# A sampled convolution beside a state-space scan: the residual row added by TensorE and copied out by ScalarE, dt's sum placed between two scans, another order at the scans' end

### What does this kernel compute?

```python
# layer 0, per image
off = einsum('nchw,oc->nohw', gn(x), w_grid) + b_grid        # where each of 9 taps samples
sampled = bilinear_sample(gn(x), base + off)                 # 4 corners per tap
x = x + conv(sampled, w_conv, stride=3)                      # <- the sum that is moved
# layer 1, four directions k over L = 128*128 positions, 128 channels, 16 states
dt = softplus(dts + dt_b)                                    # relu(z) + ln(1 + exp(-|z|))  <- dt's sum
h  = h * exp(dt * A) + (dt * u) * B                          # scan over L
y  = sum_n(h * C) + D * u
x = x + vss(y, gate, ...) + ...
```

### What does the change do?

The residual row is added by one more matmul with the identity, at the end of the convolution's group in PSUM, and ScalarE copies the result to `f_xrow` (`keep_row`, pair 3 of a chunk); VectorE's `add_x` is gone. `finish_dt` moves ahead of the second scan of pair 5, and `dt_u` stays behind that scan. At the end of the scans the last two rows' work is put in another order, ahead of and around the last sums and `keep_y`, on TensorE and ScalarE. In the next stage the first loads of gate and old output are issued ahead of the two loads of the new image. `apart` is a wait followed by a semaphore increment.

```diff
--- before.py
+++ after.py
@@ -1128,10 +1128,14 @@
                 def conv_taps(x, third):
                     if third == 0:
                         wait(pe, "row_ready", x.g)
+                    if third == THIRDS - 1:
+                        apart(pe, f"xin_loaded{x.slot}", 16 * x.half)
                     wait(pe, "samples_ready", THIRDS * x.g + third + 1)
                     for tap in range(third * PART, (third + 1) * PART):
                         last = pe.matmul(pcv[0:C, 0:W], wc[:, tap * C:(tap + 1) * C], smp[:, tap, :],
-                                         start=(tap == 0), stop=(tap == TAPS - 1))
+                                         start=(tap == 0), stop=False)
+                    if third == THIRDS - 1:
+                        last = pe.matmul(pcv[0:C, 0:W], ident[0:C, 0:C], xrow[:, x.slot, :], start=False, stop=True)
                     last.then_inc(s["conv_steps"], 1)
 
                 def fill(x, p):
@@ -1183,15 +1187,19 @@
                 if fills:
                     pe.wait_ge(s["wc_loaded"], 16)
                 chunks(pe, body)
+                if fills:
+                    conv_taps(END.ahead(-1), 1)
+                    transpose_taps(END.ahead(-1), 2)
                 for p in range(PAIRS - LAG, PAIRS):
                     add_up(END, p)
                 if fills:
-                    conv_taps(END.ahead(-1), 1)
-                    transpose_taps(END.ahead(-1), 2)
                     conv_taps(END.ahead(-1), 2)
-                    for third in range(THIRDS):
-                        transpose_taps(END, third)
-                        conv_taps(END, third)
+                    transpose_taps(END, 0)
+                    transpose_taps(END, 1)
+                    conv_taps(END, 0)
+                    transpose_taps(END, 2)
+                    conv_taps(END, 1)
+                    conv_taps(END, 2)
 
             @block.scalar
             def _(act):
@@ -1271,8 +1279,14 @@
                                    ptr[:, 0:PART * P].rearrange("p (t x) -> p t x", x=P), ACT.Copy)\
                         .then_inc(s["samples_ready"], 1)
 
+                def keep_row(x):
+                    wait(act, "conv_steps", THIRDS * (x.g + 1))
+                    act.activation(xrow[:, x.slot, :], pcv[0:C, 0:W], ACT.Copy).then_inc(s["row_ready"], 1)
+
                 def fill(x, p):
                     one, two = x.ahead(-1), x.ahead(-2)
+                    if p == 3 and two.there:
+                        keep_row(two)
                     if one.there:
                         weigh(one, 4 * p if p < 6 else 24 + 6 * (p - 6), 4 * p + 4 if p < 6 else 30 + 6 * (p - 6))
                     if p == 1 and two.there:
@@ -1315,12 +1329,18 @@
                 keep_dt(one)
                 decays(one, 0)
                 chunks(act, body)
+                if fills:
+                    take_samples(END.ahead(-1), 2)
+                    weigh(END, 0, 4 * PART)
+                    weigh(END, 4 * PART, 8 * PART)
+                    take_samples(END, 0)
                 keep_y(END)
                 if fills:
-                    take_samples(END.ahead(-1), 2)
-                    for third in range(THIRDS):
-                        weigh(END, 4 * PART * third, 4 * PART * (third + 1))
-                        take_samples(END, third)
+                    weigh(END, 8 * PART, 12 * PART)
+                    keep_row(END.ahead(-1))
+                    take_samples(END, 1)
+                    take_samples(END, 2)
+                    keep_row(END)
 
             @block.vector
             def _(dve):
@@ -1356,12 +1376,6 @@
                     dve.tensor_tensor(pair, pair, dtu[:, x.slot:x.slot + 1, :].to_broadcast([P, 2, N]), ALU.mult)\
                         .then_inc(s["dbu_ready"], 1)
 
-                def add_x(x):
-                    wait(dve, "conv_steps", THIRDS * (x.g + 1))
-                    wait(dve, f"xin_loaded{x.slot}", 16 * x.half)
-                    dve.tensor_tensor(xrow[:, x.slot, :], pcv[0:C, 0:W], xrow[:, x.slot, :], ALU.add)\
-                        .then_inc(s["row_ready"], 1)
-
                 def body(x):
                     before, coming = x.ahead(-1), x.ahead(1)
                     for p in range(PAIRS):
@@ -1370,21 +1384,15 @@
                             mul_b(x, p + 1)
                         elif coming.there:
                             mul_b(coming, 0)
+                        if coming.there and p == 5:
+                            finish_dt(coming)
                         scan(x, 2 * p + 1)
                         if coming.there and p == 5:
-                            finish_dt(coming)
                             dt_u(coming)
-                        if fills and p == 3:
-                            if x.ahead(-2).there:
-                                add_x(x.ahead(-2))
-
                 finish_dt(Chunk(0, 0, 0))
                 dt_u(Chunk(0, 0, 0))
                 mul_b(Chunk(0, 0, 0), 0)
                 chunks(dve, body)
-                if fills:
-                    add_x(END.ahead(-1))
-                    add_x(END)
 
             @block.gpsimd
             def _(pool):
@@ -1667,11 +1675,11 @@
                 for dst, src in ((cst, io["onorm"]), (avg, io["gn_avg"]), (wo, io["wo"])):
                     sp.dma_start(dst[:, :], src).then_inc(s["cst_loaded"], 16)
                 load_cols(0)
+                load_gate(0)
+                load_old(0)
                 x1 = io["x1"][nxt].rearrange("c (y x) -> c y x", x=W)
                 sp.dma_start(xp[0:C, 1:HR + 2, 1:W + 1], x1[:, 0:HR + 1, :]).then_inc(s["x_loaded"], 16)
                 sp.dma_start(xp[C:P, 0:HR + 1, 1:W + 1], x1[:, HR - 1:H, :]).then_inc(s["x_loaded"], 16)
-                load_gate(0)
-                load_old(0)
                 for dst, src in ((wb, io["wb"]), (avg2, io["grp_avg"]), (ccst, io["cst"])):
                     sp.dma_start(dst[:, :], src).then_inc(s["conv_cst_loaded"], 16)
                 for i in range(TURNS):
```

### What did one profiled run look like?

The page is one execution under the profiler, slowest core; times in us unless marked ns, Lnnn a source line. Parts: engine busy times, 40 slices in busy tenths (PEclk is TensorE's granted clock), DMA queues, the critical chain, the costliest instruction groups (busy, mean ns, idle before and its releaser), DMA issues. The chain is left out here.

```text
span 37280.8 us, 604898 instructions
## 1 busy us (share of the span) xinstructions
PE 26827.3 (72%) x138408; PEld 18013.1 (48%) x138408; DVE 33504.4 (90%) x32167; ACT 26940.1 (72%) x64788; POOL 28472.4 (76%) x17524
## 2 busy tenths in 40 slices
PE   4567777777767777677776777767777777776666
PEld 3345553555535555355544555445554455534443
DVE  2289997999969999799987999799997999979999
ACT  1168885788848888488875888668885888845555
POOL 6569993899929999299974999569993899936665
PEclk7789998889988899889988999888998899987777
DMA  4356664666646666466654666556664666644444
GB/s 120 90 173 198 203 204 136 197 199 204 203 139 193 200 204 198 141 195 202 204 184 153 197 202 204 157 178 197 203 203 137 196 200 204 204 125 152 159 161 154
DMA packets 3067310, 6684.52 MB, mean 179 GB/s; under 512 B 645626, under 2 KB 1424348, under 8 KB 3058532
## 3 DMA queue, kind: packets, MB, share of 16 engines
q1 hardware_dynamic: 2624228, 5467.96, 44.3%
q0 software_dynamic: 442368, 1208.55, 12.1%
HBM read 6049.07 MB, written 625.80 MB: 179 GB/s over the span
## 5 line engine op out<-in xcount | busy, mean ns | idle before, releaser
L1409 POOL TENSOR_TENSOR f_hc<-f_hs,f_hc 128x1024 f32<-128x1024 f32 x8192 | 19410.1, 2369 | 2154.5 <-DVE f_hs L1345 2029.2
L1345 DVE TENSOR_TENSOR_SCAN f_hs<-f_da,f_hs,f_pb 128x512 f32<-128x512 f32 x15872 | 19578.7, 1266 | 0.0
L1243 ACT ACTIVATE f_da<-f_dt,aneg 128x512 f32<-128x512 f32 x16384 | 10901.5, 713 | 3374.0 <-DVE f_hs L1345 3331.2
L1092 PE MATMUL f_pb<-f_parts,sel 96*128 96x512 bf16 x16384 | 6690.7, 426 | 7686.2 <-DVE f_hs L1345 7594.1
L1356 DVE TENSOR_TENSOR f_pb<-f_pb,f_dtu 128x1024 f32<-128x1024 f32 x8192 | 9907.8, 1209 | 92.5 <-PE f_pb L1092 86.8
L1103 PE MATMUL f_py<-ident,f_hc 128*128 128x128 f32 x65536 | 9849.6, 300 | 24.2 <-POOL f_hc L1409 24.1
L1397 POOL DMA_INDIRECT f_g<-table,f_now x8064 | 7906.5, 980 | 2276.1 <-issue 1305.0
L1103 PEld LDWEIGHTS f_py<-ident,f_hc 128*128 128x128 f32 x65536 | 8887.1, 157 | 914.2 <-issue 371.7
L1262 ACT ACTIVATE f_g<-f_g,f_wrow 128x64 f32<-128x64 f32 x32256 | 8386.4, 335 | 0.0
L1092 PEld LDWEIGHTS f_pb<-f_parts,sel 96*128 96x128 bf16 x16384 | 1612.8, 100 | 11819.4 <-DVE f_hs L1345 10916.5
L1133 PE MATMUL f_pcv<-f_smp,f_wc 128*64 128x128 f32 x16128 | 2797.3, 319 | 33.4 <-ACT f_smp L1270 32.8
(11 more groups left out here) (196 smaller groups left out, 20920.8 us busy)
## 6 DMA issues: line engine op xcount, KB each, us to landing
f_hc<-crows SPq DMA_DIRECT2D x8192, 512.0 KB, 3.6
ysum<-f_ybuf SPq DMA_DIRECT2D x1024, 256.0 KB, 4.1
f_ybuf<-ysum SPq DMA_DIRECT2D x768, 256.0 KB, 4.0
f_g<-table,f_now POOLq DMA_INDIRECT x8064
table<-a_rows SPq DMA_DIRECT2D x32, 2112.0 KB, 15.5
gatebuf<-e_gate SPq DMA_DIRECT2D x256, 256.0 KB, 2.1
h_sm<-ysum SPq DMA_DIRECT2D x224, 256.0 KB, 3.1
h_gate<-gatebuf SPq DMA_DIRECT2D x224, 256.0 KB, 3.1
```

Of the source, the lines that this page charges most:

```text
L1092: last = pe.matmul(pb[:, 2 * (p % 2) + j, :], sel[:, n:n + 1].to_broadcast([96, P]), parts[:, x.slot, :], start=True, stop=True)
L1243: act.activation(da[:, n % 4, :], dt[:, x.slot, :], ACT.Exp, scale=keep["aneg"][:, x.k * DST + n:x.k * DST + n + 1])\
L1345: dve.tensor_tensor_scan(turn(hs[:, n, :], x), turn(da[:, at, :], x), turn(pb[:, at, :], x), 0.0 if begins else hs[:, n, last_col:last_col ...
L1409: pool.tensor_tensor(hc[:, p, :], hs[:, 2 * p:2 * p + 2, :].rearrange("p a b -> p (a b)"), hc[:, p, :], ALU.mult).then_inc(s["hc_ready"], 1)
```

### How long did it take before?

| | |
|---|---|
| time, median of 3 | 37264.26 us (37263.23 to 37276.26) |
| profiled execution | 37282.6 us, span 37280.8 us |
| busy, share of the span | PE 72%, PE weight load 48%, VectorE 90%, ScalarE 72%, GpSimd 76% |
| mean granted clock of TensorE | 0.866 of full speed |
| scans, VectorE (15872 with a carry) | 19578.7 us, 1266 ns each |
| product with C, GpSimd (8192) | 19410.1 us, 2369 ns each |
| gathers beside the scans, GpSimd (8064) | 7906.5 us, 980 ns each |

### Did it help?

Run time went down by 0.93%.

The changed kernel takes 36909.33 us (median of 5, 36907.4 to 36962.64), the kernel before 37268.28 us beside it: a ratio of 0.9907, 95% interval 0.9893 to 0.992, about 359 us less. The profiled execution took 36909.33 us with a span of 36907.5 us, 373 us under the profiled span of before, whose execution was 14 us longer than the median of its kernel.

A forecast was written before the change was run, and what follows sets the result against it. VectorE set the pace, and GpSimd's 29.48 us a chunk would become the limit. Savings of 206 + 72 + 38 + 56 = 372 us gave 36892 us; with a little for new waits, 36910 us, range 36800 to 37090.

The forecast's parts named there:

- The gain in the filled scans: Scans beside layer 0: 0.46 us a chunk in two slower turns, 0.16 in two faster, 448 chunks each: 206 and 72 us.
- GpSimd's floor: Scans beside layer 0: GpSimd repeats every 29.48 us back to back, so a chunk cannot get shorter than that.
- The added matmul and copy land on engines with waits to spare.: The added matmul and ScalarE's copy: nothing was counted for their cost.
- The end of the scans: Last row of 7 filled scan stages: ScalarE weighs two thirds while GpSimd works, saving 8 us each, 56 us in all.
- The last image: 128 chunks without filling, GpSimd not near its limit: the gap alone gives 0.3 us each, about 38 us.
- The order of the next stage's loads: Other order of loads: put at nothing, as the same bytes are still wanted.
- allowance of 18 us for new waits: Whole kernel: a little allowed for new small waits, between the summed 36892 us and the predicted 36910 us.
- The way to the other side: Matmul and copy delay B or decays; VectorE waits 1 us in 896 chunks, about 37800 us; slower had chance 0.04.

### Why was the prediction right?

**The reason, first.** In the scans beside layer 0 VectorE set the pace before the change and GpSimd after it. The change takes 0.18 us (the residual add, start to start) and 0.35 to 0.48 us (dt's sum away from its reader) off VectorE's chunk of 30 us. That would leave it at 29.35 us in the first two turns and 28.98 us in the last two, by the sum of its own median steps in the trace. But GpSimd needs 29.48 us for 9 gathers and 8 products, and the chunks came out at 29.46, 29.49, 29.47 and 29.50 us. Two runs show it: one product of GpSimd cut to half in each filled chunk took 256 us off the changed kernel (36909 to 36653 us) and 3 us off the kernel before (37268 to 37265 us). TensorE's granted clock is no rival cause: it was 0.866 before the change and 0.881 after it, but only 0.865 to 0.871 in the changed kernel with GpSimd's work cut, which was 256 us faster still.

**The gain in the filled scans.** The prediction took one chunk of 29.94 us and one of 29.64 us as those of the two slower and the two faster turns, set 29.48 as what both would come to, and had 206 + 72 = 278 us. Measured by GpSimd's clock (first scan to its last product) a filled stage became 37.5 us shorter, 7 times 262 us. The mechanism held, GpSimd's floor included; the split was less exact. VectorE's chunks became 0.51 and 0.62 us shorter in the two slower turns, where 0.46 was forecast, and 0.09 and 0.18 us in the two faster ones, where 0.16 was; the second turn took 30.12 us before, more than the one read for both. Of the two savings, the add was put at 0.26 us, its duration, and is worth 0.18 from start to start, and dt's sum was put too low (see the last image below). The gain in the faster turns is small only because of the floor: with dt's sum put back alone the kernel took 219 us more, with the add put back alone 17, with both 299. VectorE is not slowed to 29.48 us at once. In most images its turn 0 ran at 29.41 to 29.43 us while GpSimd's ran at 29.52, so its lead grew. Later it was level with GpSimd, because TensorE, whose in-order queue stands at a sum that needs GpSimd's product (1424 us of such waits, 24 before), handed it B late.

**"The added matmul and copy land on engines with waits to spare."** Right inside the chunks: with GpSimd's work cut, and the matmul and the copy in place, VectorE's chunk was 29.03 and 29.01 us in turns 2 and 3, beside the 28.98 of its own steps. Not right at the stage's end. There the last row's first convolution had to wait until the row before it was copied out, and that copy stands behind 12 weighings on ScalarE. Timeline of the kernel after:

```profile
10348.49 2.96 ACT L1270 ACTIVATE f_g<-f_g,f_wrow 128x64 f32<-128x64 f32 x12
...
10351.35 0.26 ACT L1284 ACTIVATE f_xrow<-f_pcv 64x128 f32<-64x128 f32 x1
...
10351.67 0.87 PE L1135 MATMUL f_pcv<-f_smp,f_wc 128*64 128x128 f32 x6 [2.56 <-ACT f_xrow L1284]
...
10356.77 0.27 ACT L1284 ACTIVATE f_xrow<-f_pcv 64x128 f32<-64x128 f32 x1 [2.73 <-PE f_pcv L1138]
```

With the add back on VectorE, and no matmul or copy, the last row came 1.5 us sooner behind GpSimd's last product, and the next image's first scan 1.2 us sooner: some 8 us for 7 ends. The filled scans, by GpSimd's clock, cost 30 us more, so that kernel lost only about 20 us in all (17 us between the medians).

**The end of the scans.** The prediction gave the new order 8 us for each of 7 ends, 56 us. Counted from the last scan it is only 3.2 us, 22 in all. Yet the last scan is the wrong mark in a stage that GpSimd paces: GpSimd's last product starts 3.3 us behind it before and 7.4 us after. That last product in the second image is this row in the kernel before,

```profile
10431.27 2.36 POOL L1409 TENSOR_TENSOR f_hc<-f_hs,f_hc 128x1024 f32<-128x1024 f32 x1
```

and this one in the kernel after:

```profile
10342.13 2.35 POOL L1417 TENSOR_TENSOR f_hc<-f_hs,f_hc 128x1024 f32<-128x1024 f32 x1
```

From there to the last row it is 22.2 us before (to 10453.47) and 14.6 us after (to 10356.77), 7.6 us less; the mean of the 7 ends is 21.7 and 15.4, 6.3 us less. To the next image's first scan it is 3.2 + 4.1 = 7.3 us less, 51 us in all. With both savings on VectorE undone, where GpSimd's last product starts 3.2 us behind the last scan as before, the new order at the ends and of the loads alone gave 65 us.

**The last image, the term that was mis-sized.** It has no filling and no floor, so the whole of dt's sum counts. The prediction gave it 0.3 us a chunk, 38 us; it measured 56 us, 0.44 a chunk, and with dt's sum alone put back this image's scans took 3814.6 us again, as before the change. The row showed a gap of 0.26 us, but what a dependent operation costs is not the idle time alone. From the start of the sum to the start of what follows it was 0.92 to 1.03 us when dt*u followed and 0.60 us when a scan did, so 0.32 to 0.43 us, and dt*u itself, strided or plain, gained another 0.03 us. The same undersized term did little harm in the filled turns, where the floor cuts most of it off.

**The order of the next stage's loads** was put at nothing and is close to it: VectorE's first product with the gate came 12 us behind its first reduction there instead of 30, but from that reduction to the next image's scans it took 621.7 us before and 620.8 after, the mean of six images. About 1 us each is in the 51 us above.

**The sum.** 262 + 51 + 56 and 5 us ahead of the first scan are 374 us of the profiled spans; the terms foresaw 278 + 56 + 38 = 372 before an allowance of 18 us for new waits. That the total fits so closely owes something to chance: the last image's 18 us too little made up for 16 and 5 us too much elsewhere, and against the medians, 359 us apart, the allowance fitted.

**The way to the other side** asked for 1 us of new waiting on VectorE in each of 896 chunks. Its waits for B grew by 193 us in the whole run, 0.2 us a chunk, and cutting half of one product in each chunk on GpSimd took 174 of them away again.

### What carries over to other kernels?

Before a busy engine is relieved, measure the start-to-start period of the next one in the same loop: that period, and not the work removed, bounds the gain, and the part of it that each of several savings gets depends on which comes first. Here the saving below the floor showed as waits for a third engine, whose in-order queue serves both others, so follow such a wait back before blaming that engine. An operation that reads the result of the one directly ahead of it costs more than the idle time shown; compare start-to-start distances with and without another operation between them.

### What did the runs show of the hardware?

- VectorE, a 128x512 f32 sum followed by an operation that waits for its result: 0.92 to 1.03 us from start to start, though the sum lasts 0.67; followed by an independent scan: 0.60 us. With a scan between them the reader started without delay, and 0.35 to 0.48 us a chunk were saved in all. The Trainium skill (VectorE: DVE Perf Modes, "The DRAIN you can't avoid") reports a chain of 8 copies at 13.88 us with a semaphore after each or only after the last, and says that "the semaphore costs nothing extra here". Taken as the price of a chain in which each operation waits for the one directly ahead, this differs from these traces, and the measurement decides for this kernel; how much of it is the wait and how much the semaphore increment that goes with this wait was not separated.
- dt*u with a strided view of xm took 0.95 us from start to start in turns 0 and 1 and 0.58 us with a plain one in turns 2 and 3. That 0.37 us is the whole difference between VectorE's 29.35 and 28.98 us.
- GpSimd's rows of one gather and one product sum to 0.98 + 2.37 = 3.35 us, while it repeats every 3.53 us (10338.60 to 10342.13, in the kernel after). Of the difference, 0.16 us stands in the rows as issue time ahead of the gather. The Trainium skill (Perfetto Trace Analysis, "GPSIMD Engine Instruction") advises to time this engine by start-to-start spacing and not by the spans reported. This case agrees: the spans give 8 x 2.37 + 9 x 0.98 = 27.8 us a chunk, from which one would expect no floor at all, and the chunks stopped at 29.48.
